# A graph and expert kernel on one core: last rows, router and gated experts as one stage in six parts, with weights loaded a stage ahead

**Profiler page.** One profiled execution on the slowest core, in us unless ns is written; L12 is line 12 of the kernel. 1 busy time (PEld: TensorE's weight loads), 2 busy tenths in 40 slices (PEclk: granted clock), 3 DMA queues, 4 the chain that ended last, 5 costly groups with the idle time before them and its releaser, 6 DMA issues. The chain is left out here.

```text
span 5661.9 us, 84772 instructions
## 1 busy us (share of the span) xinstructions
PE 3894.2 (69%) x19824; PEld 3291.2 (58%) x19825; DVE 2028.0 (36%) x5367; ACT 1935.5 (34%) x4772; POOL 2966.6 (52%) x2583
## 2 busy tenths in 40 slices
PE   2666666666667599999765566667466556664898
PEld 1555555555565488888555556566456556663665
DVE  5444444455446511111332222233422222226333
ACT  2222222223234222222243333333633333336422
POOL 2888888888810022222037777774277777760000
PEclk9777778888886699999888778898777887886699
DMA  6766766767740255555323333332233333320000
GB/s 225 89 87 88 88 88 88 87 87 88 83 154 0 97 198 176 194 176 191 140 86 102 102 102 102 102 103 61 82 102 103 102 102 102 101 84 0 16 20 19
DMA packets 353878, 568.90 MB, mean 100 GB/s; under 512 B 61597, under 2 KB 274459, under 8 KB 350992
## 3 DMA queue, kind: packets, MB, share of 16 engines
q0 software_dynamic: 198720, 337.81, 30.2%
q1 hardware_dynamic: 150820, 226.00, 12.3%
q10 hardware_dynamic: 4268, 4.30, 0.3%
HBM read 404.84 MB, written 163.07 MB: 100 GB/s over the span
## 5 line engine op out<-in xcount | busy, mean ns | idle before, releaser
L638 POOL DMA_INDIRECT A<-h_rows,segment_sum_idx x1568 | 1537.4, 980 | 772.5 <-issue 399.6
L675 PE MATMUL bank<-A 128*128 128x128 f32 x7808 | 1247.4, 331 | 795.3 <-PEq L69 795.3
L675 PEld LDWEIGHTS bank<-A 128*128 128x128 f32 x7808 | 1182.8, 242 | 860.1 <-issue 858.4
L392 POOL DMA_INDIRECT node_sums<-T,scattered_sum_idx x784 | 1215.6, 1550 | 350.5 <-issue 225.3
L654 ACT ACTIVATE A<-A,segment_sum_edge 128x256 f32<-128x256 f32 x1568 | 667.9, 496 | 1171.7 <-DMA A<-h_rows,segment_sum_idx 1171.7
L463 PE MATMUL bank<-X,T 128*128 x1952 | 631.9, 481 | 94.8 <-PEq L69 92.3
L457 PE MATMUL bank<-T 128*128 128x128 f32 x1952 | 350.8, 336 | 425.8 <-PEq L69 425.7
L703 DVE TENSOR_TENSOR T<-T,bank 128x256 f32 x488 | 205.2, 420 | 1105.8 <-DVEq L69 1101.2
L463 PEld LDWEIGHTS bank<-X,T 128*128 128x128 f32 x1952 | 463.2, 249 | 191.9 <-issue 115.0
L457 PEld LDWEIGHTS bank<-T 128*128 128x128 f32 x1952 | 309.7, 239 | 438.9 <-issue 433.9
L498 DVE SCALAR_TENSOR_TENSOR T<-T,edges,not_after 128x128 f32<-128x128 int16 x784 | 223.7, 347 | 553.6 <-DVEq L69 511.0
(11 more groups left out here) (281 smaller groups left out, 4521.8 us busy)
## 6 DMA issues: line engine op xcount, KB each, us to landing
T<-in_L_ffn_W SPq DMA_DIRECT2D x52, 1024.0 KB
A<-in_L_ffn_W SPq DMA_DIRECT2D x52, 1024.0 KB, 8.5
T<-src_lanes SPq DMA_DIRECT2D x196, 128.0 KB, 3.4
A<-h_rows,segment_sum_idx POOLq DMA_INDIRECT x1568, 2.8
node_sums<-A SPq DMA_DIRECT2D x3, 6528.0 KB, 33.5
A<-node_sums SPq DMA_DIRECT2D x36, 512.0 KB, 5.5
h_rows<-A SPq DMA_DIRECT2D x50, 256.0 KB, 2.1
node_sums<-T,scattered_sum_idx POOLq DMA_INDIRECT x784, 4.1
```

The lines of the kernel that those rows point to most:

```text
L392: pool.indirect_dma_start(c.sum_dram[at % COPIES], bass.IndirectOffsetOnAxis(ap=idx[:, h % LR, j:j + 1], axis=0), msg[:, h % LR * G + j, : ...
L638: pool.indirect_dma_start(msg[:, h * G + j, :], None, c.h_dram, bass.IndirectOffsetOnAxis(ap=idx[:, h, j:j + 1], axis=0)).then_inc(landed[ ...
L675: mm = pe.matmul(acc[s][:, k * P:(k + 1) * P], msg[:, h * G + j, k * P:(k + 1) * P], hot[:, s, j, :], start=(j == 0), stop=(j == G - 1))
```

**Old kernel.**

| | us |
|---|---|
| median of 3 runs | 5671.06 |
| those runs | 5665.08 to 5693.91 |
| the profiled execution, its time | 5663.62 |
| its span in the profile | 5661.9 |
| its mean granted TensorE clock | 0.833 |

**Reference program.**

```python
x = x + gnn0(layernorm(x))   # sum over 100000 edges, then twice: batchnorm(h @ W + b), relu
x = x + ffn0(layernorm(x))   # 8 experts 256 -> 1024 -> 256, top 2 of a softmax
x = x + gnn1(layernorm(x))   # twice: relu(x @ w1 + b1), weighted edge sum, @ w2 + b2, batchnorms; then relu(h + residual)
x = x + ffn1(layernorm(x))   # the last part, below
```

```python
shared = relu(relu(x @ sW1 + sb1) @ sW2 + sb2) @ sW3 + sb3            # 256 -> 256 -> 128 -> 256
e_i    = relu(relu(x @ eW1[i] + eb1[i]) @ eW2[i] + eb2[i]) @ eW3[i] + eb3[i]   # 4 experts, 256 -> 128 -> 64 -> 256
gates  = softmax(x @ gW + gb); topv, topi = top_k(gates, 2); topw = softmax(topv)
out    = shared + sum over the 2 chosen experts of topw * e_i
```

**Change tried.**

- **One last stage.** norm_to_rows(residual), the last router and gated_mlp become `last_rows_and_mlp`, in six parts of four blocks (the last has five). The blocks' work of the two former stages, two parts and one part ahead, is put by hand into named points A, B, E, C, D of each block's turn ("slot") by `tail_slot`: rows of part p + 2, and turn, logits and list of part p + 1. The choice and the gates of a part are made at the end of the part before, for 8 tiles (10 in the last) at once.
- **Logits by columns.** The router's weights are the fixed side (4 columns) and 256 nodes the moving one; the list is turned back in two small transposes. GpSimd, not ACT, normalizes the rows.
- **Gates by columns.** The turned gates are spread over the hidden values' partitions by two products of 5 rows; DVE multiplies them into the hidden values of the experts (one operation of 512 columns). The third layer is then one accumulation of four products a tile into one bank, where the experts' halves go in pairs of 128 rows, and DVE adds it to X in one operation a block.
- **combine_message.** One bf16 product of 128 rows by 512 columns puts the bias into the bank: the bias is split by GpSimd into three bf16 pieces on rows 0, 32 and 64. From the third part on, a part's roots are closed inside the next part.
- **Weights ahead.** Two slots `c.w[0]`, `c.w[1]` outlive the stages; each weight is loaded during an earlier stage (`load_w`), and PE waits for that semaphore.
- **Stage ends.** `nc.Block(no_gpsimd_drain=True)` for every stage.

```diff
@@ def stage @@
-        with nc.Block() as block:
+        with nc.Block(no_gpsimd_drain=True) as block:
...
+def load_w(eng, c, slot, w_dram):
+
+    eng.dma_start(c.w[slot][:], w_dram.rearrange("(k p) n -> p k n", p=P)).then_inc(c.w_in[slot], 16)
...
@@ def scattered_sum @@
                 take(sp, lane_free[h % LR])
+            load_w(sp, c, 0, a["L0_gnn_W1"])
+            load_w(sp, c, 1, a["L0_gnn_W2"])
...
@@ def segment_sum @@
+        @block.sync
+        def _(sp):
+            load_w(sp, c, next_slot, next_w)
...
@@ def aggregate_product @@
-
-        @block.sync
-        def _(sp):
-            sp.dma_start(w[:], w_dram.rearrange("(k p) n -> p k n", p=P)).then_inc(w_in, 16)
-            sp.wait_ge(w_in, 16)
...
-            pe.wait_ge(w_in, 16)
+            pe.wait_ge(*w_ready)
...
@@ def expert_ffn @@
+            load_w(sp, c, 0, a["L1_gnn_c1_w1"])
+            load_w(sp, c, 1, a["L1_gnn_c1_w2"])
...
@@ def combine_message @@
+        bias, one = sb("bias", [P, D]), sb("one", [P, P], BF16)
+        pieces, left, third, part = sb("pieces", [P, 2, D], BF16), sb("left", [P, D]), sb("third", [P, D], BF16), sb("part", [P, D])
...
-            sp.dma_start(w[:], w_dram.rearrange("(k p) n -> p k n", p=P)).then_inc(w_in, 16)
-            sp.dma_start(bias[:], b_dram[None, :]).then_inc(b_in, 16)
+            sp.dma_start(bias[:], b_dram[None, :].to_broadcast([P, D])).then_inc(b_in, 16)
...
+        @block.gpsimd
+        def _(pool):
...
+            chain(pool, pool.tensor_copy(third[:], bias[:]), made)
+            tt(left[:], bias[:], third[:], ALU.subtract).then_inc(made, 1)
+            ts(part[:], third[:], mask[:, 0:1], None, ALU.mult).then_inc(made, 1)
...
+            for q in range(2):
+                pool.tensor_copy(pieces[:, q, :], part[:]).then_inc(one_made, 1)
...
+                pe.matmul(out[s][:], one[:], pieces[:].rearrange("p t d -> p (t d)"), start=True, stop=False, skip_group_check=True)
                 for q in range(2):
-                    at = out[s][:, q * D:(q + 1) * D]
-                    pe.matmul(at, one[:], bias[:], start=True, stop=False)
                     for k in range(KD):
-                        mm = pe.matmul(at, col[s][:, k, q * P:(q + 1) * P], w[:, k, :], start=False, stop=(k == KD - 1))
+                        mm = pe.matmul(out[s][:, q * D:(q + 1) * D], col[s][:, k, q * P:(q + 1) * P], w[:, k, :],
+                                       start=False, stop=(k == KD - 1), skip_group_check=True)
...
                     chain(dve, ins, v)
+                    if k == 0 and n >= 2:
+                        close(n - 1)
...
-                finish_stats(dve, go, done, c, v, slice(lo, hi))
-                dve.sem_inc(stats_ready[n], 1)
+                begin_stats(dve, go, c, v, slice(lo, hi))
+                if n == 0 or n == len(PARTS) - 1:
+                    close(n)
...
@@ def last_rows_and_mlp @@
+TAIL_PARTS = ((0, 4), (4, 8), (8, 12), (12, 16), (16, 20), (20, NJ))
+POINTS = ("A", "B", "E", "C", "D")
+def tail_slot(p, i):
+
+    blocks_of = lambda n: range(*TAIL_PARTS[n]) if n < len(TAIL_PARTS) else range(0)
+    adds = dict(zip([(u, at) for u in range(3) for at in "AD"], blocks_of(p + 2)))
+    steps = dict(zip([(u, at) for u in range(3) for at in POINTS],
+                     [(kind, b) for b in blocks_of(p + 1) for kind in ("turn", "logits", "list")]))
+    return (lambda at: adds.get((i, at))), (lambda at: steps.get((i, at), ("", 0)))
...
+        up, low, wide, six, seven = c.ps[0:3], c.ps[3:5], c.ps[5], c.ps[6], c.ps[7]
+        lg, turned_list = seven[0:ne, 0:BLK], seven[:, BLK:BLK + 2 * ne]
...
+            for p, (lo, hi) in enumerate(TAIL_PARTS):
+                pool.wait_ge(normed, p + 1)
+                for b in range(lo, hi):
+                    if b >= 2:
+                        take(pool, row_free[b % 2])
+                    for q in range(2):
+                        t = b * 2 + q
+                        ins = pool.tensor_scalar(row[b % 2][:, q, :], c.X[:, t, :], c.rstd[:, t:t + 1], c.shift[:, t:t + 1],
+                                                 ALU.mult, ALU.add)
+                    ins.then_inc(row_ready[b % 2], 1)
...
+                    lower()
+                    if topping:
+                        if p + 2 <= last:
+                            part_root(p + 2)
+                        first_exp(w)
+                    step(*steps("A"))
+                    rows_ahead(adds("D"))
+                    if j + 1 < NJ:
+                        upper()
+                    if topping:
+                        second_exp(w)
+                    for at in "BEC":
+                        step(*steps(at))
+                    if j + 1 < NJ:
+                        gate_to_col()
+                    rows_ahead(ahead_adds("A"))
+                    step(*steps("D"))
 
         @block.tensor
         def _(pe):
...
+            def rows_back(b):
...
+                take(pe, cols_ready[s])
+                take(pe, six_free)
+                for q in range(2):
+                    for k in range(KD):
+                        mm = pe.transpose(six[:, q * D + k * P:q * D + (k + 1) * P], col[s][:, k, q * P:(q + 1) * P], c.ident[:])
+                mm.then_inc(turned, 1)
+
+            def step(kind, b):
+                if kind == "turn":
+                    take(pe, row_ready[b % 2])
+                    if b > 0:
+                        take(pe, list_read)
+                    turn_to_cols(pe, c, row[b % 2], seven).then_inc(back, 1)
+                if kind == "logits":
+                    take(pe, x_ready)
+                    for k in range(KD):
+                        mm = pe.matmul(lg, wr[:, k, :], cols_block(c, b)[:, k, :], start=(k == 0), stop=(k == KD - 1))
+                    mm.then_inc(lg_ready, 1)
+                if kind == "list":
+                    take(pe, list_ready)
+                    for q in range(2):
+                        mm = pe.transpose(turned_list[:, q * ne:(q + 1) * ne], lists[:, q * P:(q + 1) * P], c.ident[0:ne, 0:ne])
+                    mm.then_inc(list_turned, 1)
...
+            def gates_turned(j):
+                for n, (lo, hi) in enumerate(TAIL_PARTS):
+                    if lo == j:
+                        pe.wait_ge(gated, n + 1)
...
             def lower():
                 take(pe, up_done)
-                    mm = pe.matmul(low[1][half:half + EH2, i // 2 * BLK:(i // 2 + 1) * BLK], ew2[:, i, :], e1[:, i, :],
-                                   start=True, stop=True)
+                    pe.matmul(low[1][half:half + EH2, i // 2 * BLK:(i // 2 + 1) * BLK], ew2[:, i, :], e1[:, i, :],
+                              start=True, stop=True)
+                take(pe, gate_copied)
+                for k in range(KD):
+                    mm = pe.matmul(low[0][:, 0:BLK], sw2[:, k, :], h1[:, k, :], start=(k == 0), stop=(k == KD - 1))
                 mm.then_inc(low_ready, 1)
+                for u in range(EP):
+                    mm = pe.matmul(wide[:, u * BLK:(u + 1) * BLK], spread[:, u, :], gate_col, start=True, stop=True)
+                mm.then_inc(wide_ready, 1)
+
+            def third(q):
-                    take(pe, low_done)
-                take(pe, res_free)
-                at = slice(q * P, (q + 1) * P)
-                pe.matmul(res_at(-1), h2[s][:, at], sw3, start=True, stop=False)
-                pe.matmul(res_at(-1), gate_col[s][:, at], b3, start=False, stop=True)
-                for i in range(EN):
-                    half = i % 2 * EH2
-                    mm = pe.matmul(res_at(i), e2[s][half:half + EH2, i // 2, at], ew3[half:half + EH2, i // 2, :],
-                                   start=True, stop=True)
-                mm.then_inc(res_ready, 1)
-
+                    take(pe, six_free)
+                    take(pe, e2_ready)
+                at, out = slice(q * P, (q + 1) * P), six[:, q * D:(q + 1) * D]
+                pe.matmul(out, h2[:, at], sw3, start=True, stop=False)
+                pe.matmul(out, gate_col[:, at], b3, start=False, stop=False)
+                for u in range(EP):
+                    mm = pe.matmul(out, e2[:, u, at], ew3[:, u, :], start=False, stop=(u == EP - 1))
+                if q == 1:
+                    mm.then_inc(res_ready, 1)
...
+            for b in range(*TAIL_PARTS[0]):
+                rows_back(b)
+            for b0, b1 in zip(range(*TAIL_PARTS[0]), range(*TAIL_PARTS[1])):
+                rows_back(b1)
+                for kind in ("turn", "logits", "list"):
+                    step(kind, b0)
+            pe.wait_ge(mlp_in, 16 * len(loads))
...
+            for p, (lo, hi) in enumerate(TAIL_PARTS):
+                for j in range(lo, hi):
+                    adds, steps = tail_slot(p, j - lo)
+                    if j + 1 < NJ:
+                        upper_shared(j + 1)
+                    rows_back(adds("A"))
+                    step(*steps("A"))
+                    if j + 1 < NJ:
```

(52 more changed lines are left out.)

348 lines of the change are left out of this document (250 added, 98 removed).

**Forecast.** It took time as a chain of barrier-closed stages, with PE setting the pace in the gated experts. Tail 36, message stage 10, stage ends 9, weights 10.6, less 1.2, gave 64.4 off 5663.6: 5599 us, range 5568 to 5640.

**After the run.** The kernel now needs 1.2% less time.

The changed kernel takes 5609.78 us (median of 4 runs, 5607.73 to 5614.08) beside 5673.31 for the kernel before: ratio 0.9882, 95% interval 0.9860 to 0.9903. The profiled execution took 5607.9 (span 5606.2), 55.7 less than the profiled one of before. The forecast was 5599, in a range of 5568 to 5640.

| us | before | after | difference | forecast |
|---|---|---|---|---|
| first edge sum | 1527.6 | 1533.9 | +6.4 | +1.2 |
| edge behind it | 5.8 | 1.3 | -4.5 | -4.5 |
| edge behind the routed experts | 9.9 | 1.1 | -8.9 | -4.5 |
| message stage | 124.7 | 109.1 | -15.7 | -10 |
| five product stages | 310.8 | 301.5 | -9.3 | -10.6 |

What follows compares the result with a forecast made beforehand.

Steps and rivals of the forecast that it cites:

- rival 2: Merged last stage: PE's clock falls to 0.50 in all 20 mixed slots, 5820 us in all; chance 0.06.
- rival 1: Merged last stage: slots run in order, 1 to 3 us open per slot with extra work, 5639 us; chance 0.2.
- Rival 4: Two stage ends: the drain is not what stood there; then 5608 us, inside the forecast, no chance of its own.
- my signs of being wrong: Tail: a PE gap in each slot, a clock row under 0.9, or a start of over 80 us.
- A block of the tail: Merged stage, PE time per block: 12.71 - 0.26 - 0.23 + 1.07 = 13.29 us.
- The start: Merged stage's start: first shared product some 51 us after the last statistics, lower layers from 69.3 us.
- Ends of parts: Merged stage: PE waits for the next gates at five part ends, 1 + 2 + 2 + 2 + 1 = 8 us.
- 3 for the clock's rise: Merged stage: 3 us added to its PE time for the clock's rise.
- The end: Merged stage's end: last third layer 4.3 us, then one addition instead of 3.6 us, a gain of 2.8.
- Message stage: Message stage: bf16 bias product takes blocks from 3.81 to 2.8 us, PE waits 2 and 4; gain 10, bounds 0 to 15.
- Drain: Ends of first edge sum and routed experts: no drain gains 4.5 us twice, 9, bounds 0 and 12.
- Weights: Product and two other stages: weights loaded ahead gain twice 3.3 and 2 each, 10.6 us; 1.2 lost at first edge sum.

Runs made afterwards that it cites:

- `e1_drain`: The changed kernel with the drain of GpSimd put back at every stage end: 5612.74 us, ratio 0.9900 to the kernel before.
- `e8_front`: The changed kernel with ACT's second exponential ahead of the first upper layer and the gates' copy ahead of the next part's root: 5605.16 us, last stage 459.4.
- `e6_cover`: The changed kernel with five useless PE products ahead of the wait for the gates at the end of each part but the first: 5599.65 us, last stage 455.1.
- `e7_early`: The changed kernel with the gates of parts 1 to 4 made one slot earlier: 5586.28 us, last stage 443.2.
- the experiment: The changed kernel with each weight loaded again in the stage that uses it: 5610.33 us, ratio 0.9904 to the kernel before.

**Why the prediction was right, and where its steps were wrong.**

- **What sets the time.** Right: the gain came stage by stage, and rival 2 (the clock down in all mixed slots, 5820) and rival 1 (1 to 3 us open in each slot) did not come. The second slot of each part has one wait, of 0.48, the other mixed slots none. I had 20 mixed slots; `tail_slot` makes 15 (three in each of five parts), so the rivals should have stood at 5629 and some 5764. Rival 4 (the drain doesn't stand there) fell by `e1_drain`. Of my signs of being wrong, the clock did come out under 0.9: 0.89 over the whole merged stage, with its start at 0.50 as forecast and the dips on top.
- **A block of the tail.** Forecast 13.29, measured 12.96. A tile's third layer takes 2.11 (5586.23 - 5584.12; forecast 2.16), the two gate products 1.06 (1.07). What I hadn't seen is that the two upper layers, of one form, now stand one behind the other, where 64-row products stood ahead of the experts' one: it takes 3.46 (5584.12 - 5580.66) for 3.73, the shared 1.83 for 1.94. 3.46 for 16 records is 0.216 a record, so 0.43 a full product where I had 0.47, and what is left of a tile's 2.11 over eight such records makes a change of rows about 0.2, by this estimate, where I had 0.13. Over 24 blocks 8 us better. The mixed slots, 17.38, 17.19 and 14.42, are the forecast's sums less this.
- **The start.** First shared product 49.7 us after the last statistics (forecast 51), a block of rows and router 7.5 (7.7), the shared product of the first lower layer at 67.3 (69). The gates' copy queued behind the next root (2.6 and 1.7) was there, and `e8_front` took it away.
- **Ends of parts.** Forecast five stalls of 1 + 2 + 2 + 2 + 1 = 8; measured 1.30, 2.42, 2.42, 2.64, 0.94 = 9.7. The next operation starts 0.01 to 0.02 behind each table load, so the term of 1.28 a load held. The Trainium skill ("ScalarE: Activation LUTs", "What ACT_TABLE_LOAD costs") has 2.7 for a switch, the load and a drain. The trace agrees with the load and does not show the drain.
- **The step that failed: "3 for the clock's rise".** I took the clock to rise once and stay, as before. It fell again at the longer waits: 8.3 us at half speed behind the first lower layer's start and 27.3 us in the slots cost (8.3 + 27.3) / 2 = 17.8, not 3. Seven executions of the unchanged last stage lie within 2 us of 454 us plus half the low time (27.3, 23.9, 27.3, 10.2, 27.3, 27.3, 10.2 us against 467.0, 464.8, 465.7, 458.8, 466.5, 467.0, 458.7). `e6_cover` and `e7_early` show the cause: with the waits filled or gone no dip is left between the one at the start and the last block. But a wait does not always bring one. Of the 28 waits of 1.15 to 2.81 us at the ends of the first four parts in these seven, six had none behind them, and 2.42 us had once 13.65 and once 3.4 in the same execution; what decides it stays open. Rival 2 had the mechanism, the wrong trigger: transposes in the slots did nothing. The Trainium skill ("TensorE: Matmul & The Clock Gate", "Part 4: PE-mode transpose") has transposes not count for the clock as busy time does, which would have put the danger there. Here mixed slots ran at 1.00 for 55 us and more.
- **The end.** Last third layer 6.85 us (forecast 4.3), as the clock was at 0.50 from 1.7 us into it, behind a wait of 1.36 for the multiplied values that I left out. One addition after it instead of 3.6: as forecast, 2.7 gained.
- **Sum of the tail.** -8 + 1.7 + 14.8 + 2.5 + 1.4 = 12.4 late, less 1.7 early at the start: 10.7; measured, the last product ends at 466.4 instead of 456.6, 9.8 late.
- **Message stage.** Forecast 10, got 15.7, just beyond my bound of 15. Product, four full ones and turn took 0.22, 1.72 and 0.44, where I had 0.3, 1.88 and 0.6: again records of 0.216 with no change of rows between them. I had PE wait 2 and 4 us; it waits 10.48, 1.88 and 5.32, and the clock does fall in the long ones, for 10.2 and 6.8 us. The closing, which I counted as a saving on DVE, costs 3.3. GpSimd's pieces are not hidden: they are ready at 2780.2 us, and PE's first turn starts 21.7 us after the stage's start, for 19.7 before.
- **Drain.** Mechanism right, one of two sizes off: I gave the experts' end the form of the first, 4.5, and it was 8.9. The trace of before had the row, shown above: 12.4 us behind the last issue, against 10.6 at the edge sum.
- **Weights.** 9.3 between the two traces, 6.2 in the experiment, forecast 10.6: the share of aggregate_product was 3.7 and 1.6 for twice 3.3. The three others gave 1.3, 1.9 and 0.8, where I had 2, 2 and nothing.

**What to carry to other kernels.**

A wait of PE between full stretches costs itself and half of the half-speed time behind it. That half was nothing to 7 us here, for waits of 1.15 to 2.81. So in a hand-written order, give the last dependent chain a slot of slack before trimming anything else. And cut both traces into stages before explaining a total: here one stage's scatter (17.5 us) was larger than most terms.

**What the runs showed that I had not expected.**

- The clock falls at most PE waits of 1.15 to 2.81 us between full slots (22 of 28) and stays down for 3.4 to 13.7 us of full PE. Useless products in the waits made the kernel 11.6 us faster.
- PE 96% busy for 61 us under one-row fp32 products and full ones in turn, and the clock stayed at 0.50.
- Thirteen stage ends without drain are 0.05 to 0.6 us longer than with it, 2.7 in all.
- An indirect issue of the first edge sum takes 1558 to 1560 ns in the eleven traces where GpSimd makes the bias's pieces six stages later, and 1549 or 1550 in the three where it does not.
- GpSimd's affine rows, for which no row existed, take 0.61 us a tile in the mean (50 of them, 30.0 us) and stay hidden.
